# Perceiver layer: six probability tiles in flight, products four tiles behind, and another plan for the last batch

**Profile.** The page is one execution under the profiler, slowest core; times in us unless marked ns, Lnnn a source line. Parts: engine busy times, 40 slices in busy tenths (PEclk is TensorE's granted clock), DMA queues, the critical chain, the costliest instruction groups (busy, mean ns, idle before and its releaser), DMA issues.

```text
span 405.9 us, 10867 instructions
## 1 busy us (share of the span) xinstructions
PE 361.3 (89%) x4406; PEld 268.3 (66%) x4406; DVE 333.4 (82%) x705; ACT 237.0 (58%) x489; POOL 229.3 (56%) x225
## 2 busy tenths in 40 slices
PE   0885878999999999998999999999999789997887
PEld 0343435877687778766776877687687687576665
DVE  3544986999999899978999999999889868878663
ACT  2432127666766866685667667666865766464430
POOL 2491136865895488657758865885357558531000
PEclk9997899999999999999999999999999969999997
DMA  8476875505540761275036406530450000000001
GB/s 305 182 192 143 272 276 124 124 2 177 140 93 2 238 139 32 59 219 133 2 134 161 114 3 211 127 73 2 99 137 13 2 3 2 0 2 1 2 3 52
DMA packets 15162, 40.52 MB, mean 100 GB/s; under 512 B 3780, under 2 KB 5444, under 8 KB 15108
## 3 DMA queue, kind: packets, MB, share of 16 engines
q1 hardware_dynamic: 14456, 38.78, 34.0%
q0 software_dynamic: 384, 0.79, 0.8%
q10 hardware_dynamic: 272, 0.26, 0.2%
HBM read 18.04 MB, written 0.52 MB: 46 GB/s over the span
## 4 chain that ended last, share of the span: by engine, by line
PE 56%; DVE 30%; ACT 7%; issue 4%; POOL 2%; DMA 1%; ACTq 0%; DVEq 0%; POOLq 0%
PE pj L1097 23%; DVE unit_max L847 11%; PE max_banks L1111 9%; PE bank L1036 8%; DVE probs_lo L374 7%; PE acc_banks L1058 5%; DVE k_lo L836 3%; ACT probs L616 3%; PE acc_banks L1061 2%; PE acc_banks L912 2%; DVE v_stack L841 2%; PE pj L912 2%; PE bank L1068 1%; DMA x_rows<-x 1%; PE bank L912 1%
## 5 line engine op out<-in xcount | busy, mean ns | idle before, releaser
L374 POOL TENSOR_TENSOR probs_lo<-probs 128x512 f16<-128x512 f32 x136 | 149.9, 1110 | 85.2 <-ACT probs L616 83.6
L616 ACT ACTIVATE probs<-bank 128x512 f32<-128x512 f32 (+1 forms) x208 | 121.8, 596 | 56.6 <-PE bank L1036 52.0
L847 DVE TENSOR_REDUCE unit_max<-max_banks 128x1 f32<-128x401 f32 x256 | 135.1, 567 | 13.4 <-PE max_banks L1111 12.6
L1111 PE MATMUL max_banks<-k_stack,q_stack 96*128 96x401 f16 x256 | 86.4, 341 | 12.1 <-issue 5.6
L1036 PE MATMUL bank<-q_stack,k_stack 98*128 98x128 f16 (+1 forms) x832 | 80.6, 222 | 2.3 <-ACT q_stack L656 1.1
L374 DVE TENSOR_TENSOR probs_lo<-probs 128x512 f16<-128x512 f32 (+1 forms) x72 | 73.9, 1033 | 5.4 <-ACT probs L616 5.0
L1058 PE MATMUL acc_banks<-v_stack,probs 128*128 128x65 f16 (+1 forms) x832 | 74.4, 193 | 3.8 <-DVE probs_lo L374 3.7
L1061 PE MATMUL acc_banks<-v_stack,probs_lo 128*128 128x33 f16 (+1 forms) x832 | 71.1, 180 | 0.0
L1036 PEld LDWEIGHTS bank<-q_stack,k_stack 98*128 98x128 f16 (+1 forms) x832 | 59.6, 99 | 14.7 <-ACT probs L616 2.6
L1058 PEld LDWEIGHTS acc_banks<-v_stack,probs 128*128 128x128 bf16 (+1 forms) x832 | 62.3, 99 | 9.7 <-DVE probs_lo L374 4.2
L1061 PEld LDWEIGHTS acc_banks<-v_stack,probs_lo 128*128 128x128 f16 (+1 forms) x832 | 55.7, 97 | 9.4
(11 more groups left out here) (196 smaller groups left out, 414.6 us busy)
## 6 DMA issues: line engine op xcount, KB each, us to landing
ctx<-ctxT SPq DMA_DIRECT2D x8, 1601.0 KB, 7.7
k_stack<-k_hi SPq DMA_DIRECT2D x128, 100.1 KB, 2.2
k_stack<-k_lo SPq DMA_DIRECT2D x64, 100.1 KB, 2.2
w_attn_sb<-w_attn SPq DMA_DIRECT2D x1, 1024.0 KB, 8.3
w_ffn_sb<-w_ffn SPq DMA_DIRECT2D x1, 1024.0 KB, 10.3
vectors<-vecs SPq DMA_DIRECT2D x1, 896.0 KB, 6.0
q_stack_all<-k_stack SPq DMA_DIRECT2D x12, 64.0 KB, 2.9
q_stack_all<-k_stack POOLq DMA_DIRECT2D x12, 64.0 KB, 2.6
```

The source lines that it names most:

```text
L374: eng.tensor_tensor(out=Plo[0:kn, g, :], in0=P32[0:kn, g, :], in1=P32[0:kn, g, :].bitcast(bf16)[:, 1::2], op=ALU.subtract).then_inc(done, 1)
L616: act.activation(P32[0:kn, g, :], bank[i % 2][0:kn, :], ACT.Exp, bias=EXP_SHIFT, scale=EXP_SCALE).then_inc(exp_done, 1)
L847: dve.tensor_reduce(m2[:, u // 4, u % 4:u % 4 + 1], ab2[:, u % 2, 0:UW], AX.X, ALU.max)\
L1111: pe.matmul(ab2[:, u % 2, 0:UW], Qcur[nb][0:96, g, :, :].rearrange("p h q -> p (h q)"), Ks[nb][0:96, g, a:a + UW], start=True, stop=True). ...
```

**Timings so far.**

- median of 3 runs: 404.35 us (403.37 to 407.59)
- the profiled execution: 407.82 us, span 405.9 us
- busy, share of the span: PE 89%, DVE 82%, ACT 58%, POOL 56%, PEld 66%
- copy of the maxima into the query rows, once for each batch: 8 times, first start 61.0, last 320.4 us: 37.06 us apart
- chain that ended last: PE 56%, DVE 30%, ACT 7%, issue 4%, POOL 2%

**Computes.**

```python
# x (8, 64, 256), ctx (8, 1601, 256), fp32; 16 heads of 16
def xattn(x, mem):                      # queries from x, keys and values from ctx
    kv = (mem @ W_kv).reshape(B, Nkv, 2, 16, 16)
    q = (x @ W_q).reshape(B, 64, 16, 16)
    attn = softmax(q k^T * 16 ** -0.5)  # 64 x 1601 for each head
    return (attn @ v) @ W_proj + b_proj
x = x + xattn(layernorm(x), ctx)
# attn: q, k, v with bias, layernorm of q and k, sigmoid(scores / 16 - log 64), @ v, @ Wo, * layerscale
x = x + attn(layernorm(x))
# ffn: a sigmoid gate picks the 32 best of 64 rows, 16-head softmax attention among them, scattered back
x = x + ffn(layernorm(x))
```

**Modification.** The ring of `probs` and `probs_lo` has six tiles in place of four, indexed by the running number of the step, and the products run four steps behind the scores. The queries are stacked by batch, so that the scores and the maxima read them in place: the copy Q, its two buffers and its semaphore are gone. The 2 MB of tail constants and weights are loaded after the fourth batch's key operands, in place of before the first full batch, and GpSimd folds them in during batch 6, between its low halves. The last weights (1 MB) go over the buffers of the high and low keys, and are loaded when the last of these have been copied. The plan of the last batch and the tail has another order: the first product stands after s:3, projections and norms of the first rows come later, and GpSimd's r:22 stands ahead of its X1:0.

```diff
-LAG = 3
+LAG = 4
+RING = 6
-Q_AT, M_AT, T_AT = 2, 24, 25
+M_AT, T_AT = 24, 25
+CONSTANTS_AT = [2, 5, 8, 11, 14, 17]
...
-            steps += [("Q",)] if i == Q_AT else []
...
     "PE": (
-        "s:0 s:1 OT:0:6 s:2 OT:1:4 s:3 s:4 p:0 s:5 p:1 s:6 p:2 s:7 p:3 s:8 p:4 s:9 p:5 s:10 p:6 s:11 p:7 "
-        "p:8 s:12 s:13 p:9 p:10 s:14 p:11 s:15 OT:2:6 s:16 s:17 p:12 p:13 p:14 X1:0:6 s:18 s:19 p:15 p:16 "
-        "s:20 p:17 s:21 X1:1:6 s:22 p:18 p:19 p:20 p:21 s:23 s:24 X1:2:4 s:25 XT:0:6 p:22 p:23 p:24 V:0:6 "
+        "s:0 s:1 OT:0:6 s:2 OT:1:4 s:3 p:0 s:4 s:5 p:1 s:6 p:2 s:7 p:3 s:8 p:4 s:9 p:5 s:10 s:11 p:6 s:12 "
+        "p:7 s:13 p:8 p:9 s:14 s:15 p:10 p:11 s:16 p:12 s:17 p:13 s:18 p:14 s:19 p:15 p:16 s:20 s:21 p:17 "
+        "s:22 p:18 s:23 p:19 X1:0:6 OT:2:5 p:20 s:24 s:25 X1:1:5 X1:2:4 p:21 p:22 XT:0:6 p:23 p:24 p:25 "
...
     "POOL": (
-        "r:1 r:3 r:5 r:8 r:10 r:12 r:15 r:17 r:19 X1:0 XB:0 r:22 X1:1 ON:0 XB:1 X1:2 XB:2 QK:0 QK:1 X1:3 "
+        "r:1 r:3 r:5 r:8 r:10 r:12 r:15 r:17 r:19 r:22 ON:0 X1:0 XB:0 X1:1 XB:1 X1:2 XB:2 QK:0 QK:1 X1:3 "
...
-        P32 = sb("probs", [128, 4, 512])
-        Plo = sb("probs_lo", [128, 4, 512], f16)
-        Qall = sb("q_stack_all", [128, HP, 2, B * NQ], f16)
-        Qcur = [sb(f"q_stack{i}", [98, HP, 2, NQ], f16) for i in range(2)]
+        P32 = sb("probs", [128, RING, 512])
+        Plo = sb("probs_lo", [128, RING, 512], f16)
+        Qall = sb("q_stack_all", [128, HP, B, 2 * NQ], f16)
...
+        wf = [k[:, 0:8 * D].bitcast(f32) for k in (KhF, KlF)]
...
-            kn, g = knum(i // 2), (HALVES * j + i) % 4
+            kn, g = knum(i // 2), (HALVES * b + i) % RING
...
-            sp.dma_start(vec[:, :, :], vecs).then_inc(ld_vec, 16)
-            sp.dma_start(w_projs[:, :, :], w_proj.rearrange("h p n -> p h n")).then_inc(ld_tw, 16)
-            sp.dma_start(wa[:, :, :], w_attn.rearrange("(c p) n -> p c n", p=128)).then_inc(ld_tw, 16)
-            sp.dma_start(wf[:, :, :], w_ffn.rearrange("(c p) n -> p c n", p=128)).then_inc(ld_tw, 16)
             for t in range(3):
                 for j in range(2):
                     phase(2 * t + j, 2 * t + j + 1, 1 - j, True)
+                    if (t, j) == (1, 1):
+                        sp.dma_start(vec[:, :, :], vecs).then_inc(ld_vec, 16)
+                        sp.dma_start(w_projs[:, :, :], w_proj.rearrange("h p n -> p h n")).then_inc(ld_tw, 16)
+                        sp.dma_start(wa[:, :, :], w_attn.rearrange("(c p) n -> p c n", p=128)).then_inc(ld_tw, 16)
             phase(6, 7, 1, False)
+            for mh in range(2):
+                sp.wait_ge(ks_ready[mh], 16 * KD * B)
+            for c in range(2):
+                sp.dma_start(wf[c], w_ffn[128 * c:128 * c + 128, :]).then_inc(ld_wf, 16)
...
+                    if b == B - 2 and i in CONSTANTS_AT:
+                        constants(CONSTANTS_AT.index(i))
...
-                    act.activation(Qcur[nb][0:96, :, :, :], Qall[0:96, :, :, bass.ds(n * NQ, NQ)], ACT.Copy)\
-                        .then_inc(qcur_ready, 1)
...
-                                         Qcur[j][0:98, g, :, :].rearrange("p h q -> p (h q)"),
+                                         Qall[0:98, g, b, :],
```

More of the change, by code:

```diff
@@ L88, in preparation @@
         late = [("D",) + s]
-    steps += late + [("Q",)]
+    steps += late
     more = [m for v in range(V_FIRST, 13) for m in (("W", v), ("V", v), ("D", "V", v))]
@@ L209, in perceiver_layer @@
         wa = sb("w_attn_sb", [128, 2, 4 * D])
-        wf = sb("w_ffn_sb", [128, 2, 4 * D])
         def words(buf, at, shape):
@@ L228, in words @@
             return v
+        wf = [k[:, 0:8 * D].bitcast(f32) for k in (KhF, KlF)]
         wkv32 = words(KsF[1], 0, [2, 2 * D])
-        q_hi, q_lo = (KsF[1][:, at:at + 4 * B * NQ].rearrange("p (m h n) -> p m h n", m=2, h=2)
+        q_hi, q_lo = (KsF[1][:, at:at + 4 * B * NQ].rearrange("p (m b h n) -> p m b h n", m=2, b=B, h=2)
                       for at in (2048, 10240))
@@ L258, in perceiver_layer @@
         gsm = words(VsF[0], 3072, [8, NT])
-        kblk = [[Qall[:, :, :, :].rearrange("p g h n -> p (g h n)").bitcast(f32)
+        kblk = [[Qall[:, :, :, :].rearrange("p g b n -> p (g b n)").bitcast(f32)
                  [:, 2048 * p + 1024 * c:2048 * p + 1024 * c + 1024].rearrange("p (h n) -> p h n", h=8)
@@ L303, in perceiver_layer @@
         mm_step, mm_ready, mt_ready, m_rows = sem("mm_step"), sem("mm_ready"), sem("mt_ready"), sem("m_rows")
-        qcur_ready, ks_ready = sem("qcur_ready"), [sem(f"ks_ready{i}") for i in range(2)]
+        ks_ready = [sem(f"ks_ready{i}") for i in range(2)]
         st_ready, exp_done, pv_done = sem("st_ready"), sem("exp_done"), sem("pv_done")
@@ L312, in perceiver_layer @@
         ld_vec, ld_tw, vec_ready = sem("ld_vec"), sem("ld_tail_weights"), sem("vec_ready")
+        ld_wf = sem("ld_last_weights")
         nm_step, nm_ready, sg_ready = sem("nm_step"), sem("nm_ready"), sem("sg_ready")
@@ L381, in query_rows @@
             for row, src in ((0, q_hi), (32, q_hi), (64, q_lo)):
-                eng.dma_start(Qall[row:row + 32, g, :, :], src[part, g // 4, :, :]).then_inc(done, 16)
+                eng.dma_start(Qall[row:row + 32, g, :, :], src[part, g // 4, :, :, :].rearrange("p b h n -> p b (h n)")).then_inc(done, 16)
         block = ctx.enter_context(nc.Block())
@@ L457, in _, with constants @@
                                    in1=ctx32[1][:, c, :].bitcast(bf16)[:, 1::2], op=ALU.subtract).then_inc(clo_ready, 2)
+            def constants(k):
+                if k == 0:
+                    pool.wait_ge(ld_vec, 16)
+                    pool.wait_ge(xn_ready, NT)
+                if k < NT:
+                    pool.tensor_tensor(out=x_sb[:, k, :], in0=x_sb[:, k, :], in1=b_proj, op=ALU.add).then_inc(xb_ready, 1)
+                elif k == NT:
+                    pool.wait_ge(ld_tw, 32)
+                    pool.tensor_tensor(out=wa[:, :, 3 * D:4 * D], in0=wa[:, :, 3 * D:4 * D],
+                                       in1=lscale.unsqueeze(1).to_broadcast([128, 2, D]), op=ALU.mult).then_inc(vec_ready, 1)
+                else:
+                    pool.tensor_tensor(out=vec[:, 4, :], in0=b_o, in1=lscale, op=ALU.mult).then_inc(vec_ready, 1)
             def phase(b, j, load):
@@ L495, in tail @@
                         pool.memset(v3[p][:, :, 16:17], 1.0).then_inc(v3_ones, 1)
[L497 to L504, removed]
             for t in range(3):
@@ L509, in _ @@
             pool.wait_ge(vec_ready, 2)
-            pool.wait_ge(pv_done, HALVES * (B - 1) + 4)
+            pool.wait_ge(pv_done, HALVES * (B - 1) + RING)
             pool.memset(aT[:, :, :], 0.0).then_inc(aT_zero, 1)
@@ L622, in step @@
                     for h2 in range(2):
-                        act.activation(q_hi[:, mh, h2, :], ring[mh], ACT.Copy, scale=qmask[:, h2:h2 + 1])\
+                        act.activation(q_hi[:, mh, :, h2, :], ring[mh].rearrange("p (b n) -> p b n", b=B), ACT.Copy, scale=qmask[:, h2:h2 + 1])\
                             .then_inc(qh_ready, 1)
@@ L637, in step @@
                     if kt == 0 and not (isinstance(n, int) and n == 0):
-                        act.wait_ge(pv_done, HALVES * b + 4)
+                        act.wait_ge(pv_done, HALVES * b + RING)
                     act.wait_ge(pj_ready, p + 1)
@@ L643, in step @@
                         .then_inc(hi_done, 1)
[L644 to L650, removed]
-                    act.activation(Qcur[nb][0:96, :, :, :], Qall[0:96, :, :, bass.ds(n * NQ, NQ)], ACT.Copy)\
-                        .then_inc(qcur_ready, 1)
                 elif s[0] == "T":
                     act.wait_ge(mt_ready, n + 1)
-                    act.activation(Qcur[nb][96:98, :, :, :].rearrange("p g h q -> p (g h q)"),
-                                   ab2[96:98, :, :].rearrange("p a n -> p (a n)"), ACT.Copy)\
+                    act.activation(Qall[96:98, :, n, :],
+                                   ab2[96:98, :, :].rearrange("p a (g n) -> p (a g) n", g=4), ACT.Copy)\
                         .then_inc(m_rows, 1)
                 elif s[0] == "E":
-                    act.wait_ge(pv_done, HALVES * (b + 1) + 4)
+                    act.wait_ge(pv_done, HALVES * (b + 1) + RING)
                     act.activation(vlo_part[:, :, :].rearrange("p (a g) n -> p a g n", a=2),
@@ L825, in step @@
                     for h2 in range(2):
-                        dve.scalar_tensor_tensor(out=q_lo[:, mh, h2, :], in0=ring[mh], scalar=qmask[:, h2:h2 + 1],
-                                                 in1=q_hi[:, mh, h2, :], op0=ALU.mult, op1=ALU.subtract)\
+                        dve.scalar_tensor_tensor(out=q_lo[:, mh, :, h2, :], in0=ring[mh].rearrange("p (b n) -> p b n", b=B), scalar=qmask[:, h2:h2 + 1],
+                                                 in1=q_hi[:, mh, :, h2, :], op0=ALU.mult, op1=ALU.subtract)\
                             .then_inc(ql_ready, 1)
@@ L880, in _ @@
         def _(pe):
-            pe.sem_inc(pv_done, 4)
```

(21 more changed lines are left out.)

**Effect.** The edit cost 1.8% of the run time.

The changed kernel takes 411.97 us (median of 4 runs, 409.51 to 413.12) against 405.97 us in the runs beside it (403.37 to 408.14): ratio 1.018, 95% interval 1.0142 to 1.0219. The ratio is that of the fast runs alone; the two medians by themselves give 1.015, so the kernel is slower by 1.5 to 1.8%. The profiled execution is its fastest one (409.51 us, span 407.1 us), and the profiled one of before was one of its longer ones (407.82 us), so the two traces differ by only 1.2 us of span. What differs in all runs is the clock granted to TensorE over the span: 0.971, 0.963, 0.966 and 0.962 in the four runs of the changed kernel, 0.984 on average in 45 later runs of the kernel before, which lie between 0.971 and 0.991.

The account below looks back on a forecast made before the run. TensorE and VectorE were taken to share the limit in the full batches, so only idle time could be won. From 404.35 us, minus 2.5, 1 and 1.5, plus 0.5, gave about 399.9, stated as 399.8 us; range 395.0 to 404.3 us.

Parts of the forecast that it names:

- Full batches: Seven full batches: less TensorE waiting for low halves and VectorE waiting for row maxima; about 4 us possible, 2.5 us counted.
- The first copy of the queries: Full batches: the removed ScalarE copy looks critical, but the next matmul follows 2.3 us later, so no gain was counted.
- Last batch: Last batch's start: a deeper ring may soften the stall and the 0.50 clock at 328 to 330 us; minus 1 us.
- GpSimd's norm behind a low half: Near the last batch's end: the low half that products wait for goes ahead of the norm's mean and power; minus 1.5 us.
- Tail: Start of the tail: later projections and norms in the new plan lengthen it; plus 0.5 us.
- Loads and constants: Moved loads and constants cost nothing, as the queue and GpSimd are free where they go.
- The strongest way to the other side: Last batch at half clock 6 us longer, costing 3 us; full batches give nothing: 406.5 us. Slower by over 1%: 0.07.

**Why the prediction was wrong.**

It said 399.8 us, 1.1% faster; the kernel takes 411.97 us and is 1.5 to 1.8% slower than the kernel before. The cause shown is the new written plan of the last batch and the tail: with the old plan in the otherwise changed kernel it takes 403.34 us (ratio 0.9984, interval 0.9947 to 1.0022), and with the new plan alone in the kernel before 412.67 us (ratio 1.0214, interval 1.0156 to 1.0273). Most of the time is lost in TensorE's clock, by the account of span and clock over all runs: span × (1 − clock) is 14.1 us for the changed kernel and 6.5 us for the one before, 7.6 us more for 6.1 us more of span, while span × clock is 395.0 against 396.4 us. Eight other arrangements of plan and ring fit the same sum within 2.3 us. This part is argued and not shown by an intervention: no run had the new plan at a clock as high as the old plan's.

Step by step:

- **Full batches: minus 2.5 us expected** from TensorE's waits for the low halves and VectorE's for the maxima. The waits for low halves were there and went, but they were mis-sized: the 3.7 us that were counted for these batches came from a window that also held the last batch, and only 1.6 us lay in the seven. VectorE's wait for the maxima fell from 7.7 to 7.2 us. The batches did not get resolvably shorter (259.4 to 258.5 us in the two traces, 258.5 to 262.0 us over all eight traces with the ring of six). The change was also taken to add no work to VectorE, and it does add time: the same 56 low halves took it 59.15 us in the seven batches before and 61.21 us after, while GpSimd's 126 stayed level. Columns: start:end, length, then PE, PEld, DVE, POOL; clock, DMA; before and after:

```profile
61.00:320.40 259.40, 61.06 (x718) 47.32 (x718) 59.15 (x56) 138.04 (x126) 1.00 0.38 100
59.90:318.40 258.50, 59.97 (x714) 46.79 (x714) 61.21 (x56) 137.38 (x126) 0.99 0.42 113
```

  In the seven other traces with six tiles it is 62.6 to 63.5 us, in the other one with four 59.73 us. A likely reason is that VectorE and GpSimd make low halves at the same time more often. In the last batch of the changed kernel, the timeline (start, us, engine, count) shows five of VectorE's in a row at 1.23 us each beside GpSimd's, and two at 0.65 us while GpSimd mostly waits:

```profile
329.19 6.17 DVE L375 TENSOR_TENSOR probs_lo<-probs 128x512 f16<-128x512 f32 x5 [0.22 <-ACT probs L629]
336.10 1.30 DVE L375 TENSOR_TENSOR probs_lo<-probs 128x512 f16<-128x512 f32 x2 [0.74 <-ACT probs L629]
...
331.48 2.73 POOL L375 TENSOR_TENSOR probs_lo<-probs 128x512 f16<-128x512 f32 x2 [0.16 <-ACT probs L629]
```

  The Trainium skill, page "SBUF — State Buffer", section "Who interferes with whom", says that a VectorE instruction with two inputs in SBUF contends with a GpSimd instruction that reads SBUF. This is such a pair (each subtracts one view of `probs` from another), and the trace agrees, with 1.23 against 0.65 us.
- **The first copy of the queries, taken to hide:** not contradicted. The kernel before with the new plan alone still has this copy, and its seven batches begin at 60.0 us, within the 59.0 to 61.6 us of the kernels without it.
- **Last batch: minus 1 us, as a deeper ring may soften the low clock.** The size came about right: the stage went from 27.9 to 27.0 us, and to 26.4 or 26.5 us in the three traces with the ring of six and the old order (in one of them with the first product early). The stall by the ring was real. ScalarE's exponents waited for products to free a tile in the last batch of the kernel before, and no longer do so in the changed one:

```profile
ACT probs L616 <- PE acc_banks L1061: 4.3, 10, 1.2
```

  What failed is that the low clock was taken as a thing that the change could only soften. It depends on the order: the new order took 33.3 us at a clock of 0.74 with the ring of four, and 27.0 us at 0.92 with six; the old order with six took 26.5 us at 1.00. The new order is not shorter even at full clock: with only its first product moved back, the stage took 26.7 us at 1.00.
- **GpSimd's norm behind a low half: minus 1.5 us.** The low half did come sooner, 18.8 us after the last maxima copy in place of 22.0, but the norm's steps, 0.59 and 0.96 us, stayed on the chain. They now stand ahead of the transpose of that norm, where TensorE waits 1.44 us with nothing else to do. The wait moved, it was not removed; and behind it the clock fell to half at 344.5 us. Together with the ring's, this term had 2.5 us for a stage that gained 0.9.
- **Tail: plus 0.5 us.** This is the step that failed by size and by kind. The middle of the tail took 45.7 us at 0.94 against 42.0 at 1.00. At full clock it took 42.2 us in the kernel before with the new plan, and 42.6 us in the two kernels with more warm-up matmuls, so the order itself costs 0.2 to 0.6 us there, near what was priced (with the new order of the batch and the old tail behind it, it took 43.3 us at full clock). The clock, which was not priced, is the larger part: at 0.94 the stage of 45.7 us has 2.7 us of lost clock. Behind it, in the last section, TensorE pauses for 1.1 us for nothing that the profile shows; with the old tail it does not.
- **Loads and constants at no cost:** not contradicted. The kernel with all of these and the old plan is level with the one before.
- **The strongest way to the other side**, 406.5 us by a longer half-clock stretch in the last batch and nothing from the full batches, was right in kind and too small: it had 3 us of lost clock, and 7.6 us more is what the runs show (14.1 less 6.5). Its chance of 0.07 was far too low. The range ended at 404.3 us, below even that rival.

A plan that makes TensorE wait at new places, in a stretch that already had a clock of 0.88, could as well worsen the clock, and the diff showed the first product ahead of the fifth scores.

What stays open is what exactly brings the clock down, and how much of the loss is the order's own. With the old plan TensorE was busy for only 2.26 of 4 us at one place of the tail and kept its full clock. With 12 more warm-up matmuls at each of the two gaps of 1.44 and 1.41 us, both low stretches behind them vanished, others grew, a pause of 2.09 us without a visible cause came in, and the kernel took 411.03 us. With the first product alone put back behind the fifth scores it took 408.85 us (ratio 1.0125, 1.0064 to 1.0186). The new order up to the end of the last batch with the old tail behind it costs 0.6%, the reverse 0.5%, the whole 1.8%. So the loss is spread over the plan, and no single gap was found that carries it.

**What to carry to other kernels.**

Where TensorE is the busiest engine and stretches of the profile already show a lowered clock, a new order can change the clock, and a forecast needs a term for that in both directions. Compare the mean clock over several runs before the chains of two traces: here ten kernels with spans from 401.8 to 411.2 us agree in span × clock within 2.3 us. A step that is moved from one wait to another gains nothing unless the engine behind the new wait has other work; look for what it does meanwhile. Count a wait in the stage that it is counted for: of 3.7 us of waits, 2.1 lay outside the batches that were to gain from them. And undo a bundled change part by part: with the written plan put back, the ring, the lag, the query layout and the loads together were level with the kernel before, and the plan was the loss.

**What the runs showed of the hardware that was not expected.**

TensorE fell to its half clock in stretches where it was never idle for longer than 1.44 us at a time (the last batch and the middle of the tail in the changed kernel). The Trainium skill, page "TensorE: Matmul & The Clock Gate", section "A second HAM failure mode: psum-queue depth-cycling", tells of a kernel whose clock went down and up because TensorE stood idle briefly but often; these traces agree with that in part, as the clock fell behind waits of 1.37 to 1.44 us, but in the kernel with the old plan a stretch with TensorE busy 2.26 of 4 us kept its full clock. The same kernel's runs differ in it: 45 runs of the kernel before had mean clocks from 0.971 to 0.991 and times from 401.99 to 408.71 us. And more useless matmuls did not raise the mean clock reliably: 0.968 against 0.966 without them, and, where the first product stood later, 0.973 against 0.976. TensorE can also pause for 0.5 to 2.1 us in or just behind a run of small matmuls while the profile shows nothing that it waits for: all six traces with the new tail have this, and none of the four with the old one.
